# Slot-expert stage of a fused embedding model: a fourth pair of weight buffers, the residual rows loaded last, the last turn's results copied within SBUF

## The chip, the cores and the metric

The kernel runs on one core of a Trainium2 chip. The time is device microseconds of one execution; several executions are measured and their median is given. The profile is of one execution, with times in us from its first instruction (the span's start).

## What is computed

A small model over 32 sequences of 48 tokens (16 image patches, 32 text tokens) of width 192: patch and text embedding, then two layers, each an attention-like part and an expert part. The change touches only the last part, the soft mixture of slot experts (`_L1_ffn_ref`), cut here to what matters (h is the token array, xn its normalised rows):

```python
xn, phin = l2norm(x, 2), scale * l2norm(phi, 0)
logits = einsum('bmd,dnp->bmnp', xn, phin)        # 64 slots n, p = 1
d = softmax(logits, axis=1)                       # over the tokens m
c = softmax(logits over all slots, axis=-1)       # over the slots n
xs = einsum('bmd,bmnp->bnpd', xn, d)
hid = gelu(einsum('bnpd,ndh->bnph', xs, w1) + b1) # w1: 64 x 192 x 768
ys = einsum('bnph,nhd->bnpd', hid, w2) + b2       # w2: 64 x 768 x 192
y = einsum('bnpd,bmnp->bmd', ys, c)
h = h + y
```

Every slot has its own expert, so all of w1 and w2 (2 x 37.7 MB in float32) is read from HBM once.

## The kernel before, in words

The stages run one after another as blocks of their own: `embed`, `prepare`, `attend`, `route`, `routed`, and last `slots` (line 1925), which starts at about 969 us. Only `slots` is changed, and the shape of one DRAM tensor in `build`. SP issues the DMAs of this stage, PE, ACT and DVE compute, POOL clears two parts of `xsT`.

**The start.** SP asks for the constants, then for `xn` (the normalised rows, 1.18 MB, L1979) and `h` (the residual rows, as large, L1980); both come from DRAM token by token, in pieces of 192 floats, 768 bytes. `h` lands in `keep_h_all`, a buffer that all stages share, and is needed only in the last step, where y is added to it. Then SP asks for the weights of the first three turns.

**Weights.** There are TURNS = 16 turns of EPT = 4 experts. A turn has a first part (w1) and a second part (w2) of 2.36 MB each (2304 KB in the profile), laid out so that each of the 128 partitions gets one contiguous row of 18432 bytes. There are WBUFS = 3 pairs of buffers. `load_first(j)` (L1983) and `load_second(j)` (L1986) fill pair j % 3. The order is written out by hand on SP's queue: after three whole pairs it waits for `h_ps` 1 (first product of turn 0 done) and asks for w1 of turn 3; then for each j it waits for `h_ps` j+2 and asks for w1 of turn j+4, waits for `y_sb` j+1 (results of turn j copied out), stores those results (L1999), and asks for w2 of turn j+3.

**Routing weights.** PE makes the logits twice, by slots (`dT`) and by tokens (`C`), from `xT` (in `keep_xT_all`). ACT and DVE make the softmaxes. PE turns `dT` back (L2048; counted by `dt_ps`), DVE masks it by sequence into `Dp` (L2190), and `C` into `Cp` (L2201), after which it raises `c_nrm`. PE makes `xs` from `xn` and `Dp` (L2059), ACT copies it to `xsT` (L2147).

**Turns.** PE runs `first(0)`, then for each j `turned(j)` (L2084), `first(j+1)` (L2071, L2072, L2076), `second(j)` (L2096). DVE copies the first product out (`hidden`), adds the bias (`bias`), copies the result into `yall` (`result`, L2223). ACT applies Gelu (L2152). The result of a turn stands in `yall[:, j, :]` with a partition for each pair of expert and sequence.

**The end.** The last product needs the results with slots on partitions, so they go through DRAM: each turn is stored to `y_dram` (L1999), and when all 16 stores have landed (`y_st`), SP reads them back as `ys`, in the room of w2's buffer 0 (L2004, two DMAs, one for each parity of the sequence, in pieces of 768 bytes). PE turns `Cp` (L2112), ACT copies it to `CT` (L2155), DVE adds the bias b2 to `ys` in four steps (L2235), PE multiplies `CT` by `ys` in eight groups (L2122), and DVE adds each group to `h` (L2240). PE's groups 4 to 7 reuse PSUM banks and wait for DVE's additions 1 to 4. SP stores `h` in two halves, after additions 4 and 8 (L2009).

Of the kernel before, what the change touches and what calls it, by code (L numbers as in the profile page):

```python
# [21 lines left out]
ALU = mybir.AluOpType  # L22
# [1902 lines left out]
def slots(nc, t, keep, h_dram, xn_dram, y_dram, out):  # L1925
# [6 lines left out]
    with ExitStack() as ctx:  # L1932
# [3 lines left out]
        h, xT, ident = keep["h"], keep["xT"], keep["ident"]  # L1936
# [4 lines left out]
        dT, dred = sb("dT", [SLOTS, B, SEQ]), sb("dred", [SLOTS, 2, B])  # L1941
        C, cred = sb("C", [HALF, PAIRS, SLOTS]), sb("cred", [HALF, 2, PAIRS])
        own = sb("own", [HALF, 2])
        Dp, Cp = (sb(n, [HALF, PAIRS, 2, SLOTS]) for n in ("Dp", "Cp"))
        CT = sb("CT", [128, PAIRS, PAIR])
        xsT = sb("xsT", [128, SLOTS // 2, 4, B])
        WBUFS = 3
        w1 = [sb(f"w1{u}", [128, EPT // 2 * 3, SHID]) for u in range(WBUFS)]
        w2 = [sb(f"w2{u}", [128, EPT * HCH, D]) for u in range(WBUFS)]
        b1, b2 = sb("b1", [128, SLOTS, HCH]), sb("b2", [128, D])  # L1950
        hrow, hT = sb("hrow", [128, 2, HALF * 4]), sb("hT", [128, HCH, EPT, B])
        ys = w2[0][:, 0:PAIRS, :]
# [10 lines left out]
        y_turns = y_dram.rearrange("(j e) b d -> j (e b) d", e=EPT)  # L1963
# [3 lines left out]
        def bank(i, rows, cols):  # L1967
            return ps[i][0:rows, 0:cols]

        @block.sync  # L1970
        def _(sp):
            sp.dma_start(phi[:], t["phi"]).then_inc(q["phi_in"], 16)
            sp.dma_start(scl[:], t["phi_scale"].partition_broadcast(HALF)).then_inc(q["phi_in"], 16)
            for dst, src in ((own, "own"), (b1, "slot_b1")):
                sp.dma_start(dst[:], t[src]).then_inc(q["c_in"], 16)
            for bb in range(2):
                sp.dma_start(b2[SLOTS * bb:SLOTS * bb + SLOTS, :], t["slot_b2"]).then_inc(q["c_in"], 16)

            sp.dma_start(xn, xn_dram.rearrange("(r p) d -> p r d", p=PAIR)).then_inc(q["xn_in"], 16)  # L1979
            sp.dma_start(h[:], h_dram.rearrange("(r p) d -> p r d", p=PAIR)).then_inc(q["h_in"], 16)  # L1980

            def load_first(j):
                sp.dma_start(w1[j % WBUFS][:].rearrange("p c n -> p (c n)"), t["slot_w1"][j]).then_inc(w1_ld[j % WBUFS], 16)  # L1983

            def load_second(j):
                sp.dma_start(w2[j % WBUFS][:].rearrange("p c n -> p (c n)"), t["slot_w2"][j]).then_inc(w2_ld[j % WBUFS], 16)  # L1986

            for j in range(WBUFS):
                load_first(j)
                load_second(j)  # L1990

            sp.wait_ge(q["h_ps"], 1)
            load_first(WBUFS)
            for j in range(TURNS):
                if j + 1 + WBUFS < TURNS:
                    sp.wait_ge(q["h_ps"], j + 2)
                    load_first(j + 1 + WBUFS)
                sp.wait_ge(q["y_sb"], j + 1)
# [19 lines left out]
        def _(pe):  # L2018
# [44 lines left out]
            def first(j):  # L2063

                u = j % WBUFS
                pe.wait_ge(w1_ld[u], 16 * (j // WBUFS + 1))
                for c in range(2):
                    cols = slice(SHID // 2 * c, SHID // 2 * (c + 1))
                    for i in range(EPT // 2):
                        x, at = xsT[:, EPT // 2 * j + i], 2 * B * i  # L2070
                        nc.tensor.matmul(ps[c][at:at + B, 0:SHID // 2], x[:, 0, :], w1[u][:, 3 * i, cols], start=True, stop=False)  # L2071
                        nc.tensor.matmul(ps[c][at + B:at + 2 * B, 0:SHID // 2], x[:, 3, :], w1[u][:, 3 * i + 2, cols],  # L2072
                                         start=True, stop=False)
                    for i in range(EPT // 2):
                        x, at = xsT[:, EPT // 2 * j + i], 2 * B * i
                        last = nc.tensor.matmul(ps[c][at:at + 2 * B, 0:SHID // 2], x[:, 1:3, :].rearrange("p k b -> p (k b)"),  # L2076
                                                w1[u][:, 3 * i + 1, cols], start=False, stop=True)
# [10 lines left out]
            def second(j):  # L2088
                u = j % WBUFS
                pe.wait_ge(w2_ld[u], 16 * (j // WBUFS + 1))  # L2090
# [3 lines left out]
                for c in range(HCH):  # L2094
                    for e in range(EPT):
                        last = nc.tensor.matmul(ps[4][B * e:B * e + B, 0:D], hT[:, c, e, :], w2[u][:, HCH * e + c, :],  # L2096
# [31 lines left out]
        def _(act):  # L2128
# [30 lines left out]
        def _(v):  # L2159
# [40 lines left out]
            for bb in range(2):  # L2200
                last = op.tensor_scalar(Cp[:, :, bb, :], C[:], own[:, bb:bb + 1], None, ALU.mult)  # L2201
                ch.mark(last)
            ch.wait()
            op.memset(cred[:, 0, 0:1], 0.0).then_inc(q["c_nrm"], 1)
# [41 lines left out]
def build(nc, t):  # L2246
# [9 lines left out]
    y_dram = dram("y_dram", SLOTS, B, D)  # L2256
# [146 lines left out]
```

## Time and profile before

| | |
|---|---|
| runs | 1206.4, 1200.7, 1205.1 us; median 1205.1 |
| profiled execution | 1204.1 us, its span 1202.4 us |
| busy over the span | PE 809.1 us (67%), DVE 582.9 (48%), ACT 288.4 (24%), POOL 236.7 (20%) |
| SP's DMA queue | 191.8 MB, 44.3% of 16 engines' span |
| slot stage | 968.8 us to the end, 233.6 us |
| in it, from 1024 to 1171 us | DMA share 1.00, 423 GB/s, PE 102.7 us busy |
| after the last weights, 1171.4 us to the end | 31.0 us |

How to read it: the first two rows are times of whole executions; the profiled execution is 1.7 us longer than its span. Busy shares are means over stages with different limits. The last three rows are of the stage that is changed. A DMA share of 1.00 means that all 16 DMA engines of the core were busy throughout.

### The profile page before, as it was taken

The numbers are of one execution on the slowest core, as the hardware profiler recorded it, in microseconds if no ns is written. First come the engines' busy times: TensorE is split into PE (matmuls) and PEld (weight loads), VectorE is DVE, ScalarE is ACT, GpSimd is POOL, SyncE is SP. The second block draws the span as 40 slices with busy tenths as digits, with TensorE's granted clock in tenths as the row PEclk, the third lists the DMA queues.
The fourth block names the chain that finished last, engine by engine and source line by source line (L and its number), as shares of the span: only waits on it lengthen the run. The fifth ranks groups of instructions, "written<-read, shape, count | busy, mean of one in ns | idle before, by whom it ended". The sixth has DMA issues, their size and how long they took to land. (4 is left out here: it accounts for less than half of the span.)

```text
span 1202.4 us, 22840 instructions
## 1 busy us (share of the span) xinstructions
PE 809.1 (67%) x8857; PEld 480.8 (40%) x8857; DVE 582.9 (48%) x1522; ACT 288.4 (24%) x510; POOL 236.7 (20%) x238
## 2 busy tenths in 40 slices
PE   6991996431899996742499868765662178966663
PEld 2451762221677765521245434332331056333232
DVE  7643338987699974888211112232225423322222
ACT  1121334210477771201212211111111123100000
POOL 5001000000111100176000445375704400000000
PEclk8995998785799997765689979876765577988886
DMA  9014020003930000852488899998992289999994
GB/s 308 21 24 102 1 28 26 0 0 85 423 142 2 2 2 17 288 233 69 156 290 262 267 384 392 333 337 262 337 283 81 78 238 381 412 425 428 427 393 96
DMA packets 137898, 241.63 MB, mean 201 GB/s; under 512 B 34688, under 2 KB 108576, under 8 KB 132160
## 3 DMA queue, kind: packets, MB, share of 16 engines
q1 hardware_dynamic: 92160, 191.77, 44.3%
q10 hardware_dynamic: 37696, 32.43, 8.2%
q0 software_dynamic: 7936, 16.00, 4.3%
q8 instruction: 69, 1.13, 0.4%
q14 instruction: 37, 0.30, 0.1%
HBM read 185.75 MB, written 54.39 MB: 200 GB/s over the span
## 5 line engine op out<-in xcount | busy, mean ns | idle before, releaser
L1871 DVE COPY rd_yb<-psO 128x256 f32<-128x256 f32 (+1 forms) x112 | 55.0, 491 | 253.9 <-PE psO L1749 107.9
L1819 ACT ACTIVATE rd_xT<-psT 128x512 f32<-128x512 f32 (+1 forms) x112 | 53.2, 489 | 274.7 <-issue 106.9
L1708 PE MATMUL psT<-keep_ident,keep_h_all 128*128 128x128 f32 x336 | 76.5, 333 | 42.1 <-DMA keep_h_all<-x_slots 30.2
L1651 POOL DMA_INDIRECT rd_got<-f_slots,keep_pos x48 | 47.0, 980 | 137.0 <-DMA f_slots<-rd_yb 122.9
L1708 PEld LDWEIGHTS psT<-keep_ident,keep_h_all 128*128 128x128 f32 x336 | 37.7, 154 | 78.9 <-DMA keep_h_all<-x_slots 31.1
L1123 POOL DMA_INDIRECT x_slots<-keep_oT_all,keep_pos x48 | 47.7, 994 | 84.2 <-DVE keep_pos L1458 69.9
L1651 POOL DMA_INDIRECT rd_got<-r_slots,keep_pos x48 | 49.5, 1031 | 65.5 <-DVE keep_oT_all L1907 40.6
L2096 PE MATMUL pss<-w_s,hT_s 128*32 128x192 f32 x768 | 40.3, 366 | 24.2 <-DMA w_s<-in_slot_w 24.2
L914 PE MATMUL psY<-S,mix 128*96 128x288 f32 x192 | 54.7, 438 | 0.4 <-DVE GX L1039 0.4
L1123 POOL DMA_INDIRECT g_slots<-keep_xT_all,keep_pos x48 | 47.0, 978 | 34.9 <-DVE keep_xT_all L1882 20.9
L2209 DVE COPY hrow_s<-pss 128x384 f32<-128x384 f32 x32 | 16.4, 553 | 76.5 <-PE pss L2076 76.5
L1775 PE MATMUL psO<-rd_wd,rd_xT 128*32 128x192 f32 x384 | 29.7, 435 | 29.3 <-DMA rd_wd<-in_r_know 29.3
L897 PE MATMUL psSc<-keep_qkT,QX 96*48 96x48 f32 x768 | 21.4, 214 | 40.0 <-DVE QX L1033 40.0
L2152 ACT ACTIVATE hT_s<-hT_s 128x768 f32<-128x768 f32 x16 | 13.5, 842 | 141.5 <-DVE hT_s L2217 141.5
L2071 PE MATMUL pss<-w_s,xsT_s 128*32 128x384 f32 x128 | 31.4, 570 | 21.6 <-DMA w_s<-in_slot_w 20.5
L869 POOL TENSOR_TENSOR aq<-keep_kn,keep_qn4c 128x576 f32<-128x576 f32 x16 | 18.4, 1150 | 125.2 <-DVE wq L1047 125.1
L1728 PE MATMUL psO<-keep_fixed,rd_xT 128*32 128x128 f32 (+1 forms) x768 | 39.9, 307 | 4.4 <-ACT rd_xT L1819 3.2
L2096 PEld LDWEIGHTS pss<-w_s,hT_s 128*32 128x32 f32 x768 | 25.9, 122 | 42.1 <-DMA w_s<-in_slot_w 31.8
L914 PEld LDWEIGHTS psY<-S,mix 128*96 128x96 f32 x192 | 32.3, 175 | 19.7 <-issue 7.6
L662 PE MATMUL psf<-wvT,xst 96*48 96x192 f32 x128 | 24.8, 351 | 22.5 <-ACT xst L702 22.5
L247 PE MATMUL psH<-quad,w1g 128*128 128x512 f32 x72 | 35.9, 643 | 4.7 <-DMA side<-in_x_sides 4.7
L1775 PE MATMUL psO<-keep_fixed,rd_xT 128*32 128x192 f32 x384 | 30.1, 441 | 10.3 <-ACT rd_xT L1819 9.6
(358 smaller groups left out, 1696.2 us busy)
## 6 DMA issues: line engine op xcount, KB each, us to landing
w_s<-in_slot_w SPq DMA_DIRECT2D x32, 2304.0 KB, 29.2
rd_wd<-in_f_know SPq DMA_DIRECT2D x124, 96.0 KB
rd_wd<-in_r_know SPq DMA_DIRECT2D x124, 96.0 KB
x_slots<-zeros SPq DMA_DIRECT2D x12, 896.0 KB, 11.9
keep_h_all<-x_slots SPq DMA_DIRECT2D x28, 384.0 KB
r_slots<-rd_yb ACTq DMA_DIRECT2D x28, 384.0 KB
g_slots<-zeros SPq DMA_DIRECT2D x8, 896.0 KB, 21.4
f_slots<-rd_yb ACTq DMA_DIRECT2D x28, 256.0 KB
```

The lines of the kernel that those rows point to most:

```text
L247: return nc.tensor.matmul(psH[m][:], w1g[:, g, part, 128 * m:128 * m + 128], patches(g, part), start=(g == 0 and part == 0), stop=(g == GC ...
L662: last = nc.tensor.matmul(out, xst[:, u, half, SEQ * bb:SEQ * bb + SEQ], wv_[:, half, :], start=(half == 0), stop=(half == 1))
L914: last = nc.tensor.matmul(Yv[:, bb, :], mix[:, k, :], S[k][:, bb, :], start=(k == 0), stop=(k == 1))
L1123: nc.gpsimd.indirect_dma_start(slots_in, bass.IndirectOffsetOnAxis(pos[:, 2 * i + bank, k:k + 1], 0), rows, None).then_inc(scat, 16)
L1651: nc.gpsimd.indirect_dma_start(got[bank][:, i - HT * half, k, :], None, SLOTS_OUT[bank][half], bass.IndirectOffsetOnAxis(pos[:, 2 * i + ba ...
L1708: last = nc.tensor.transpose(psT[n % 4][0:width, at:at + 128], xb[G % ROWBUFS][:, lo:lo + width], ident[:])
L1728: last = nc.tensor.matmul(out[SLOT * s:SLOT * s + SLOT], x[lo:hi, at:at + SLOT], buf[lo:hi, w:w + RANK], start=(i == 0), stop=(i == 1))
L1775: last = nc.tensor.matmul(psO[n % 4][SLOT * s:SLOT * s + SLOT, D * j:D * j + D], xT[n % 4][:, at:at + SLOT], ring[:, D * i:D * i + D], sta ...
L1819: last = nc.scalar.activation(xT[n % 4][:, 0:2 * each], psT[n % 4][:, 0:2 * each], ACT.Copy)
L1871: op.tensor_copy(yb[G % ROWBUFS][:, cols * h:cols * h + cols], psO[n % 4][:, 0:cols]).then_inc(y_sb, 1)
L2071: nc.tensor.matmul(ps[c][at:at + B, 0:SHID // 2], x[:, 0, :], w1[u][:, 3 * i, cols], start=True, stop=False)
L2096: last = nc.tensor.matmul(ps[4][B * e:B * e + B, 0:D], hT[:, c, e, :], w2[u][:, HCH * e + c, :], start=(c == 0), stop=(c == HCH - 1))
```

## The change

Four things are done, all in `slots`.

1. **A fourth pair of weight buffers.** WBUFS is 4. The fourth pair (turns 3, 7, 11, 15) is made of halves: w1 in 9216-byte rows of `keep_h_all` and of a new tensor `w1d`, w2 in a new tensor `w2d` and in `keep_xT_all`. Each load of it is two DMAs. `dT` now lies in `w2d`, so SP waits for `dt_ps` 2 before it asks for w2 of turn 3. `Cp` and `CT` now lie in w1's buffer 0, and DVE makes `Cp` (`own_columns`) after the result of turn 12.
2. **The residual rows last.** `h` lies in w1's buffer 1 and is asked for after everything else, behind the reads of the results.
3. **Results by parity.** `y_dram` is laid out by parity of the sequence; each turn's store is two DMAs of 64 rows of 768 bytes. The results of turns 0 to 14 are read back by two DMAs of 60 partitions with 12288 contiguous bytes each. SP waits for 15 turns' stores only.
4. **The last turn within SBUF.** The results of turn 15 are not stored. Eight DMAs, four issued by SP and four by ACT (ahead of its copies of `CT`), copy them from `yall` to `ys`, each 16 rows of 768 bytes into one partition (12 KB). DVE waits for all ten DMAs into `ys`.

```diff
+        W1C, W2C = EPT // 2 * 3, EPT * HCH
+        last_w1 = (keep["h_all"][:, 0:W1C // 2 * SHID], sb("w1d", [128, W1C // 2 * SHID])[:])
+        last_w2 = (sb("w2d", [128, W2C // 2 * D])[:], keep["xT_all"][:, 0:W2C // 2 * D])
+        dT, dred = last_w2[0][0:SLOTS, 0:B * SEQ].rearrange("p (b m) -> p b m", m=SEQ), sb("dred", [SLOTS, 2, B])
...
-        WBUFS = 3
+        WBUFS = 4
...
+        Cp = w1[0][0:HALF, 0:NP].rearrange("p (r b n) -> p r b n", b=2, n=SLOTS)
+        CT = w1[0][:, NP:NP + PAIRS * PAIR].rearrange("p (r m) -> p r m", m=PAIR)
+        h = w1[1][0:HALF, 0:PAIRS * D].rearrange("p (r d) -> p r d", d=D)
+        ys = w2[0][:, 0:PAIRS * D].rearrange("p (r d) -> p r d", d=D)
...
+        def loads(j):
+            return (j // WBUFS + 1) * (2 if j % WBUFS == WBUFS - 1 else 1)
+        EARLY = EPT * (TURNS - 1)
+        def last_rows(eng, first_expert):
+            eng.wait_ge(q["y_sb"], TURNS)
+            for e in range(first_expert, first_expert + 2):
+                for bb in range(2):
+                    at = SLOTS * bb + EARLY + e
+                    eng.dma_start(ys[at:at + 1, :, :], yall[B * e + bb:B * e + B:2, TURNS - 1, :]).then_inc(q["ys_in"], 16)
...
-            sp.dma_start(h[:], h_dram.rearrange("(r p) d -> p r d", p=PAIR)).then_inc(q["h_in"], 16)
+            def load(whole, halves, src, loaded, j):
+                u = j % WBUFS
+                if u < WBUFS - 1:
+                    sp.dma_start(whole[u][:], src[j]).then_inc(loaded[u], 16)
+                    return
+                n = whole[0].shape[1] // 2
+                for i in range(2):
+                    sp.dma_start(halves[i], src[j][:, n * i:n * i + n]).then_inc(loaded[u], 16)
...
-            for j in range(WBUFS):
+            for j in range(WBUFS - 1):
                 load_first(j)
                 load_second(j)
+            load_first(WBUFS - 1)
+            sp.wait_ge(q["dt_ps"], 2)
+            load_second(WBUFS - 1)
             sp.wait_ge(q["h_ps"], 1)
             load_first(WBUFS)
             for j in range(TURNS):
                 if j + 1 + WBUFS < TURNS:
                     sp.wait_ge(q["h_ps"], j + 2)
                     load_first(j + 1 + WBUFS)
+                if j == TURNS - 1:
+                    break
                 sp.wait_ge(q["y_sb"], j + 1)
-                sp.dma_start(y_turns[j], yall[:, j, :]).then_inc(q["y_st"], 16)
+                for bb in range(2):
+                    sp.dma_start(y_turns[bb][j], yall[bb::2, j, :]).then_inc(q["y_st"], 16)
                 if j + WBUFS < TURNS:
                     load_second(j + WBUFS)
-            sp.wait_ge(q["y_st"], 16 * TURNS)
+            sp.wait_ge(q["y_st"], 2 * 16 * (TURNS - 1))
             for bb in range(2):
-                sp.dma_start(ys[SLOTS * bb:SLOTS * bb + SLOTS, :, :],
-                             y_dram.rearrange("n (r b) d -> b n r d", b=2)[bb]).then_inc(q["ys_in"], 16)
+                sp.dma_start(ys[SLOTS * bb:SLOTS * bb + EARLY, :, :], y_dram[bb][0:EARLY]).then_inc(q["ys_in"], 16)
+            last_rows(sp, 0)
+            sp.dma_start(h, h_dram.rearrange("(r p) d -> p r d", p=PAIR)).then_inc(q["h_in"], 16)
...
                 nc.scalar.activation(hT[:], hT[:], ACT.Gelu).then_inc(q["h_act"], 1)
+            last_rows(act, 2)
...
                 result(j)
+                if j == TURNS - WBUFS:
+                    own_columns()
             bias(TURNS - 1)
             result(TURNS - 1)
-            v.wait_ge(q["ys_in"], 2 * 16)
+            v.wait_ge(q["ys_in"], (2 + 8) * 16)
...
-    y_dram = dram("y_dram", SLOTS, B, D)
+    y_dram = dram("y_dram", 2, SLOTS, PAIRS, D)
```

What is left out of it: PE reads the fourth pair through `piece`, which picks the half, waits for two landings per load of that pair (`loads`), and `own_columns` holds the former lines L2201 to L2204.

## Rows read from the trace of the kernel before

**Rows 1.** Chain of waits, in order of time: start, us, what

```profile
1143.23 3.68 PE pss L2096 x48
...
1147.68 23.69 DMA w_s<-in_slot_w
...
1171.42 2.20 PE pss L2096 x48
...
1173.64 0.37 DVE yall_s L2223
...
1174.03 1.59 DMA y_dram<-yall_s
...
1175.64 0.57 SPq L2004
...
1176.25 9.77 DMA w_s<-y_dram
...
1186.05 0.97 DVE w_s L2235
...
1187.16 7.14 PE pss L2122 x32
...
1194.32 0.55 DVE keep_h_all L2240
```

**Rows 2.** Windows: us, PE, PEld, DVE, ACT, POOL busy, clock, DMA share, GB/s

```profile
974.00:984.00 10.00, 9.19 (x38) 4.13 (x38) 2.12 (x3) 1.77 (x3) 0.00 (x0) 0.83 1.06 218
985.00:1018.00 33.00, 30.49 (x267) 26.65 (x270) 14.29 (x17) 14.36 (x14) 0.00 (x0) 0.82 0.99 419
1018.00:1024.00 6.00, 4.87 (x34) 1.45 (x30) 2.04 (x4) 0.68 (x1) 0.00 (x0) 0.84 0.53 157
1024.00:1171.00 147.00, 102.72 (x1158) 45.35 (x1150) 36.05 (x75) 12.80 (x16) 0.00 (x0) 0.91 1.00 423
```

**Rows 3.** The same view in steps of 2 us around the refill

```profile
1016.00:1018.00 2.00, 2.00 (x8) 0.38 (x12) 0.00 (x0) 0.00 (x0) 0.00 (x0) 0.50 0.95 400
1018.00:1020.00 2.00, 2.00 (x12) 0.30 (x4) 0.00 (x0) 0.00 (x0) 0.00 (x0) 0.51 0.13 55
1020.00:1022.00 2.00, 0.87 (x8) 0.64 (x6) 1.02 (x2) 0.00 (x0) 0.00 (x0) 1.00 0.75 138
1022.00:1024.00 2.00, 2.00 (x19) 0.51 (x20) 1.02 (x2) 0.68 (x1) 0.00 (x0) 1.00 0.70 276
```

**Rows 4.** DMA issues from 958 to the end: KB each, median us to landing

```profile
w_s<-in_slot_w SPq DMA_DIRECT2D x32, 2304.0 KB, 29.2
...
yall_s<-unit_dram SPq DMA_DIRECT2D x1, 1152.0 KB, 8.5
keep_h_all<-h_tok SPq DMA_DIRECT2D x1, 1152.0 KB, 13.3
```

**Rows 5.** DMA issues of the last 35 us

```profile
y_dram<-yall_s SPq DMA_DIRECT2D x2, 96.0 KB, 2.6
```

**Rows 6.** Timeline of the SP queue: start, us taken by the issue

```profile
974.05 4.62 SPq L1983 DMA_DIRECT2D w_s<-in_slot_w  x1
...
1020.27 5.48 SPq L1983 DMA_DIRECT2D w_s<-in_slot_w  x2
...
1168.34 6.01 SPq L1999 DMA_DIRECT2D y_dram<-yall_s  x2
```

**Rows 7.** Timeline of the last two turns, PE and ACT

```profile
1165.73 2.16 PE L2096 MATMUL pss<-w_s,hT_s 128*32 128x192 f32 x48 [0.89 <-DMA w_s<-in_slot_w]
...
1169.79 0.84 ACT L2152 ACTIVATE hT_s<-hT_s 128x768 f32<-128x768 f32 x1 [10.43 <-DVE hT_s L2217]
```

**Rows 8.** Timeline of the routing weights, PE and DVE

```profile
994.88 1.10 PE L2048 MATMUL pss<-keep_ident,dT_s 64*96 64x64 f32 x16 [1.11 <-DVE dT_s L2186]
...
1001.56 1.41 DVE L2201 TENSOR_SCALAR Cp_s<-C_s,own_s 96x1024 f32<-96x1024 f32 x2
```

**Rows 9.** Window of the first stage, loads of x_quads, x_sides and W1

```profile
7.00:13.00 6.00, 2.22 (x10) 0.26 (x2) 5.77 (x9) 2.76 (x1) 4.98 (x10) 1.00 1.00 424
```

More of the change, by code:

```diff
@@ L1934, in sb @@
             return ctx.enter_context(nc.sbuf_tensor(name + "_s", shape, dt))
-        h, xT, ident = keep["h"], keep["xT"], keep["ident"]
+        xT, ident = keep["xT"], keep["ident"]
         yall = sb("yall", [128, SLOTS // EPT, D])
@@ L1962, in slots @@
         XS = ((0, slice(0, 128), all_, 0), (1, slice(128, D), top, 0), (1, slice(0, 64), low, 1), (2, slice(64, D), all_, 1))
-        y_turns = y_dram.rearrange("(j e) b d -> j (e b) d", e=EPT)
+        y_turns = [y_dram[bb].rearrange("(j e) r d -> j (e r) d", e=EPT) for bb in range(2)]
         scope = ctx.enter_context(ExitStack())
@@ L1968, in bank, with piece @@
             return ps[i][0:rows, 0:cols]
+        def piece(whole, halves, u, i, width):
+            if u < WBUFS - 1:
+                return whole[u][:, width * i:width * i + width]
+            n = whole[0].shape[1] // width // 2
+            return halves[i // n][:, width * (i % n):width * (i % n) + width]
+        def loads(j):
[7 more added lines that the diff above has]
+                    eng.dma_start(ys[at:at + 1, :, :], yall[B * e + bb:B * e + B:2, TURNS - 1, :]).then_inc(q["ys_in"], 16)
         @block.sync
@@ L2065, in first @@
                 u = j % WBUFS
-                pe.wait_ge(w1_ld[u], 16 * (j // WBUFS + 1))
+                pe.wait_ge(w1_ld[u], 16 * loads(j))
                 for c in range(2):
@@ L2070, in first @@
                         x, at = xsT[:, EPT // 2 * j + i], 2 * B * i
-                        nc.tensor.matmul(ps[c][at:at + B, 0:SHID // 2], x[:, 0, :], w1[u][:, 3 * i, cols], start=True, stop=False)
-                        nc.tensor.matmul(ps[c][at + B:at + 2 * B, 0:SHID // 2], x[:, 3, :], w1[u][:, 3 * i + 2, cols],
+                        nc.tensor.matmul(ps[c][at:at + B, 0:SHID // 2], x[:, 0, :], piece(w1, last_w1, u, 3 * i, SHID)[:, cols], start=True, stop=False)
+                        nc.tensor.matmul(ps[c][at + B:at + 2 * B, 0:SHID // 2], x[:, 3, :], piece(w1, last_w1, u, 3 * i + 2, SHID)[:, cols],
                                          start=True, stop=False)
@@ L2076, in first @@
                         last = nc.tensor.matmul(ps[c][at:at + 2 * B, 0:SHID // 2], x[:, 1:3, :].rearrange("p k b -> p (k b)"),
-                                                w1[u][:, 3 * i + 1, cols], start=False, stop=True)
+                                                piece(w1, last_w1, u, 3 * i + 1, SHID)[:, cols], start=False, stop=True)
                 last.then_inc(q["h_ps"], 1)
@@ L2089, in second @@
                 u = j % WBUFS
-                pe.wait_ge(w2_ld[u], 16 * (j // WBUFS + 1))
+                pe.wait_ge(w2_ld[u], 16 * loads(j))
                 pe.wait_ge(q["h_act"], j + 1)
@@ L2095, in second @@
                     for e in range(EPT):
-                        last = nc.tensor.matmul(ps[4][B * e:B * e + B, 0:D], hT[:, c, e, :], w2[u][:, HCH * e + c, :],
+                        last = nc.tensor.matmul(ps[4][B * e:B * e + B, 0:D], hT[:, c, e, :], piece(w2, last_w2, u, HCH * e + c, D),
                                                 start=(c == 0), stop=(c == HCH - 1))
@@ L2198, in _, with own_columns @@
             ch.then(op.tensor_tensor(C[:], C[:], spread(cred[:, 1], SLOTS), ALU.mult))
[L2200 to L2204, printed above, removed]
+            def own_columns():
+                for bb in range(2):
+                    ch.mark(op.tensor_scalar(Cp[:, :, bb, :], C[:], own[:, bb:bb + 1], None, ALU.mult))
+                ch.wait()
+                op.memset(cred[:, 0, 0:1], 0.0).then_inc(q["c_nrm"], 1)
             def hidden(j):
```

15 lines of the change are left out of this document (7 added, 8 removed).

## The prediction, made before the changed kernel was run

> **What bounds the kernel now.** I read the chain of waits first, from its end backwards. Its last 23 us (1171.4 to 1194.9) are one serial string: the last w2 lands, PE's second part, DVE's copy, the store, the read back from DRAM, DVE's bias, PE's last product, DVE's last addition. Before that the chain is little else than weight DMAs [rows 1]. The windows say what kind of DMA bound this is: from 1024 to 1171 us the DMA engines are busy throughout and move 423 GB/s, while PE is busy for 102.7 of 147 us [rows 2]. So in this stretch a further buffer brings nothing; only bytes, their rate, and time in which the queue is empty count. Two stretches ahead of it are worse: 974 to 984 us moves only 218 GB/s with the engines fully busy (xn and h, in pieces of 768 bytes), and 1018 to 1024 us moves 157 GB/s [rows 2]. The 2-us windows show the second as a hole: 400, then 55, 138, 276 GB/s [rows 3]. The six first loads are through, and the seventh is asked for only at 1020.27 us, when turn 0's first product is done [rows 6].
>
> I call T the landing of the last w2, now 1171.4 us. The change acts on T (parts 1, 2) and on what follows it (parts 3, 4); the two add up, since nothing that follows T can start before it except the reads counted below.
>
> **Part 1, the fourth pair.** It removes the hole. Without it 6 us at 423 GB/s would have moved 2538 KB, and 157 GB/s moved 942: 1596 KB are missing, or **3.8 us** [rows 2]. Bounds: 1.8 us if only the empty window of 1018 to 1020 closes (55 instead of 423), 4.6 if also the 400 before it and a slow start after it go [rows 3]. Does the queue stay full? Weights start at 979.5 us (below), and w1 of turn 3 is asked for at once. w2 of turn 3 waits for `dt_ps`, which comes at 996 us, the end of the 16 transposes [rows 8]; seven loads of 2.36 MB at 419 GB/s take 39.4 us, until about 1019, so this wait is hidden by 23 us, and nothing else of SP's is due before 1020. The eighth load ends near 1024.5; the ninth is asked for at 1020.3, some 4 us ahead. I take the hole as closed. From then on seven loads are outstanding instead of five, 39 us instead of 29, which is only a longer time to landing [rows 4]. The halves bring eight more DMAs on SP, and the stores by parity fourteen, at under 0.6 us each (the issue of L2004, [rows 1]), in a queue that is 40 us ahead: nothing. Their rows are 9216 instead of 18432 bytes. No row shows that size; rows of 12 KB moved 424 GB/s [rows 9], which is nearest, so I cost it at nothing; the other bound, 768-byte pieces at 218, is a rival below. `Cp` moves 1.4 us of DVE [rows 8] from the start to turn 12, where PE waits for weights anyhow (a turn's 4.8 MB take 11.4 us, and PE is busy 70% of that stretch, [rows 2]); nobody but the last transposes waits for it. That `Cp`, `CT` and `dT` share rooms costs nothing either: each room's last reader is turns ahead.
>
> **Part 2, residual rows last.** In front they cost 1.18 MB at 218 GB/s, **5.4 us** of full queues [rows 2]; xn landed 8.5 us and h 13.3 us after being asked for, 0.6 us apart, so h took 5.4 us by this view too [rows 4]. Weights thus start 5.4 us earlier. The 4.62 us in which SP was held in the first weight issue [rows 6], behind both big row loads, costs nothing before or after, since the engines are full then. The Trainium skill (DMA: Bandwidth & Descriptors, section Specifications) puts line rate at 512 bytes and more; 768-byte pieces at about half the rate of the weights contradict it. By the page h would have cost 2.8 us and the forecast would be 2.6 us longer; I go by the row.
>
> **Order at the end.** w2 of turn 15 is now asked for after the result of turn 12, not 13, so one store fewer precedes it: 98 KB, **0.2 us** off T, and three instead of two stores follow it. T becomes 1171.4 - 3.8 - 5.4 - 0.2 = **1162.0 us**. Between w2 of turns 14 and 15 there are 5.7 us now (1165.7 to 1171.4), and PE, DVE and ACT need 4.9 of them (Gelu ends at 1170.6) [rows 7]. One second part took 3.68 us at the lower clock instead of 2.20 [rows 1]; if it falls there, up to 1 us is lost. I count 0.
>
> **Parts 3 and 4, after T.** Before: T + 2.6 results copied, +4.3 stored, +14.7 read back, +23.5 the last addition ends [rows 1].
> - Stores: turn 14's result exists before T. Now its store, asked for at 1168.34 [rows 6] and queued behind w2, lands 3.6 us later, at T + 0.6 (the last two stores have a median of 2.6, the last 1.6, [rows 1, 5]). With a third store in the queue, 98 KB at 218 GB/s: T + 1.1.
> - Early read: SP asks at T + 1.1 (0.57 us per issue). After the hole, the restart cost 2.0 us of full rate over 4 us [rows 3]; 1.47 MB at 423 GB/s are 3.5 us, and about 0.6 us pass to the landing. That is T + 7.2, against 10.4 us from ask to landing now (0.57 + 9.77, [rows 1]) for 768-byte pieces.
> - Last rows: asked for at T + 2.7 by SP and ACT, four each at up to 0.57 us; they lie behind the early read and move 12 KB each. I give them 0.6 us: T + 7.8 for the tenth landing. ACT's copies of `CT` start 2.3 us later at most, behind these issues, and are needed only at T + 8.8. Nearest row: a store of eight times the size, alone, 1.59 us [rows 1]. Bounds: none at all, or one after the other per queue, 4 x 1.59 from T + 2.7, which is T + 9.1.
> - DVE's four bias steps, 0.97 us each: T + 11.7 [rows 1].
> - h: asked for at T + 5.0, behind all this, data from T + 7 on, 5.4 us, 0.6 to landing: **T + 13.0**. So h is late by 1.3 us: this is what takes the place of the wait removed.
> - DVE's eight additions of 0.55: the fourth at T + 15.2, the eighth at T + 17.4; PE's groups 4 to 7 (7.14/8 = 0.9 us each) start after addition 1 at T + 13.6 and end at T + 17.2, so addition 8 ends at **T + 17.8**.
> Saved: 23.5 - 17.8 = **5.7 us**. Bounds: 8.5 if no row above is late (the chain of now with results at T + 6), 0 if read and h together take as long as the round trip does now.
>
> **Sum.** 3.8 + 5.4 + 0.2 + 5.7 = 15.1 us off the profiled execution's 1204.1 us: 1189.0. The median of the runs stands 1.0 above that execution: **1190 us**.
>
> **Rivals.**
> (a) *Small copies or h end the wait.* The serial price above puts the results at T + 9.1 and h behind them at T + 15.3; or h's small pieces slow down beside ACT's copies. For it: h is 1.3 us late already, and eight 12-KB copies have no row. Against: all their bytes are 0.1 MB. The tail saves 0 to 3.5, the total 9.5 to 13: 1192 to 1196. The same page of the skill (section Bandwidth) calls transfers under 64 KB descriptor-dominated, which speaks for this; no row here shows a 12-KB copy within SBUF.
> (b) *The hole stays.* If the ninth load is asked for too late, or the queue restarts slowly, 3.8 us come back: 1194. Against it: 4 us of backlog.
> (c) *More than forecast.* h hidden, restart quick: the tail saves 8.5, the hole 4.6: 1186 to 1187.
> (d) *The change does nothing where it matters.* The stretch at 423 GB/s is unchanged by any buffer; if the hole only moves (a stall in a later turn) and the tail's gain is lost, part 2 alone is left, in part given back by the late h: 1 to 5 us, 1200 to 1204.
> (e) *Slower: the half rows.* Eight loads go as rows of 9216 bytes. At the rate of the 768-byte pieces (218 GB/s) one takes 10.8 us instead of 5.6, eight 42 us: 1190 + 42 = 1232 us. It decides against the change from 1.9 us per load on, at about 315 GB/s. For it: size matters in this trace, 218 against 423. Against: 12-KB rows run at full rate [rows 9], and 9 KB is far nearer to these.
>
> **How the numbers follow.** A measurement of this kernel tells about 0.5% (6 us) from no change. Forecast (1187 to 1192): 0.62. (a) 0.18, (b) 0.04, (c) 0.08, (d) 0.04, (e) 0.02; 0.02 for small losses of other kinds. Faster by over 0.5%: forecast, (a), (b), (c) and a part of the rest, 0.93. Within 0.5%: 0.04. Slower: 0.03, (e) and half of the unnamed. The range reaches over (a), (b) and (c) with the runs' spread of some 3 us to either side of the median: 1184 to 1197.
>
> **What would show it.** The windows: over 400 GB/s from about 980 us without a gap to T, with no 2-us window under 350. Weight landings: median near 39 us instead of 29.2, 40 issues instead of 32. T at 1162. The chain: after T no second part and no store, but stores of turns 12 to 14, the early read near 6 us, then h ahead of DVE's first addition; its last addition at T + 18. Wrong would be: T above 1166 (a hole, or slow half rows: windows under 400 GB/s where the fourth pair loads), ten landings after T + 9, or h landing after T + 15.

## The result, and the profile after

Over 20 runs of each, the changed kernel has a median of 1195.1 us (1187.8 to 1209.1), the kernel before 1201.9 (1195.8 to 1216.6); the ratio is 0.993 with a 95% interval of 0.9912 to 0.9948. The ratio and its interval leave out one execution of each kernel, the one more than 1.5% above that kernel's fastest. So it is faster by 0.7%, 8 us, where 15 were forecast. The profiled execution took 1195.8 us with a span of 1194.1.

The stages ahead of the changed one differ by a few us from execution to execution, so I count from S, the start of the stage's first DMA (phi, 968.8 us before, 969.7 after), and T, the landing of the last w2. Three numbers describe a run: S to T, T to the results in `ys` (the start of DVE's first bias step), T to the end of DVE's last addition.

| | S to T | T to ys | T to last addition | S to last addition |
|---|---|---|---|---|
| before | 202.6 | 14.7 | 23.5 | 226.1 |
| forecast | 193.2 | 7.8 | 17.8 | 211.0 |
| after | 194.3 | 13.5 | 22.5 | 216.8 |

Each row is one profiled execution; the changed kernel was profiled a second time later (after again, in the last table) and gave 194.3, 13.3 and 23.1. The weight stream did nearly what was forecast (8.2 us of 9.4, unrounded), the tail hardly anything (1.0 us of 5.7). The windows of the changed kernel (us, then PE, PEld, DVE, ACT and POOL busy, the TensorE clock, DMA share, GB/s) answer to [rows 2]:

```profile
974.00:984.00 10.00, 8.43 (x27) 3.25 (x27) 1.09 (x3) 1.99 (x4) 0.00 (x0) 0.82 0.98 273
985.00:1018.00 33.00, 29.29 (x301) 25.74 (x299) 15.20 (x17) 14.60 (x14) 0.00 (x0) 1.00 1.00 424
1018.00:1024.00 6.00, 6.00 (x79) 2.79 (x78) 2.40 (x5) 0.84 (x1) 0.00 (x0) 1.00 1.02 425
1024.00:1163.00 139.00, 98.97 (x1093) 44.50 (x1092) 34.98 (x74) 11.79 (x14) 0.00 (x0) 0.90 1.00 421
1165.00:1180.00 15.00, 6.57 (x69) 5.18 (x70) 2.83 (x4) 1.64 (x4) 0.00 (x0) 0.63 0.94 183
```

The hole is gone: 425 GB/s where 157 stood, and 421 until the last weights; no 2-us window from 982 to 1160 us lies under 385. The first row already holds weights (273 instead of 218). The last row is the tail: the DMA engines are 94% busy and move only 183 GB/s.

The DMA issues from 958 us on (KB each, median us to landing):

```profile
w_s<-in_slot_w SPq DMA_DIRECT2D x24, 2304.0 KB, 31.4
...
y_dram<-yall_s SPq DMA_DIRECT2D x30, 48.0 KB, 28.2
w_s<-y_dram SPq DMA_DIRECT2D x2, 720.0 KB, 7.0
...
w_s<-h_tok SPq DMA_DIRECT2D x1, 1152.0 KB, 9.3
...
w_s<-yall_s SPq DMA_DIRECT2D x4, 12.0 KB, 5.6
w_s<-yall_s ACTq DMA_DIRECT2D x4, 12.0 KB, 5.9
```

The weights' time to landing rose from 29.2 to 31.4 us, not to 39: SP could ask earlier, but is held in its issues. Its timeline shows it (start, us taken by the issues):

```profile
1041.89 4.60 SPq L2039 DMA_DIRECT2D y_dram<-yall_s  x2
...
1048.50 9.77 SPq L2039 DMA_DIRECT2D y_dram<-yall_s  x2
```

Two issues of a 48-KB store take 9.8 us instead of 1.1. It costs nothing that the windows show, since the engines stay full meanwhile. The 7.0 us of the early read and the 5.6 and 5.9 of the copies within SBUF need care: all ten raise one count, `ys_in`, and the profile gives its increments to them in the order of asking, however they were mixed. What is certain is the tenth landing, and the DMA packets in the trace: the 120 rows of 12288 bytes of the early read moved from T + 2.1 to T + 10.7, ACT's small copies, asked for from T + 5.1 on, mostly from T + 8 to T + 11.3. The same holds for these three times in every run below that has small copies beside an early read. The chain of waits at the end answers to [rows 1]:

```profile
1138.13 25.89 DMA keep_xT_all<-in_slot_w
1164.02 0.93 issue
1164.95 3.77 PE pss L2137 x48
...
1168.74 0.37 DVE yall_s L2267
...
1169.13 0.62 ACTq L1995
...
1169.79 0.85 ACTq L1995
...
1170.67 0.63 ACTq L1995
...
1171.33 6.18 DMA w_s<-yall_s
...
1177.53 0.97 DVE w_s L2281
...
1178.64 7.28 PE pss L2163 x32
...
1185.94 0.55 DVE w_s L2286
```

After T (1164.02) the second part starts 0.9 us late, since Gelu has only just ended (at 1164.85), and takes 3.77 us instead of 2.20. ACT then issues its copies, and the fourth one lands 6.18 us later. h does not appear: it landed 17.0 us after T (asked for at 1171.68, 9.3 us), just as DVE ended its bias steps.

### The profile page after: what moved, and what is told of

It is laid out like the page before. It is cut to its first block and busy times, and to the rows that moved or that the text cites. A ratio compares the mean times of both kernels' runs of the same rounds, so it can differ in the third digit from the quotient of the medians.

```text
span 1194.1 us, 22873 instructions
## 1 busy us (share of the span) xinstructions
PE 812.6 (68%) x8857; PEld 484.5 (41%) x8857; DVE 582.7 (49%) x1522; ACT 289.4 (24%) x510; POOL 235.4 (20%) x238
## 5 line engine op out<-in xcount | busy, mean ns | idle before, releaser
L1123 POOL DMA_INDIRECT g_slots<-keep_xT_all,keep_pos x48 | 46.7, 973 | 36.7 <-DVE keep_xT_all L1882 22.6
L2193 ACT ACTIVATE hT_s<-hT_s 128x768 f32<-128x768 f32 x16 | 13.5, 842 | 137.4 <-DVE hT_s L2261 137.4
L2137 PE MATMUL pss<-w_s,hT_s 128*32 128x192 f32 x576 | 32.6, 387 | 18.6 <-DMA w_s<-in_slot_w 18.6
L247 PE MATMUL psH<-quad,w1g 128*128 128x512 f32 x72 | 35.2, 633 | 4.8 <-DMA side<-in_x_sides 4.8
L1775 PE MATMUL psO<-keep_fixed,rd_xT 128*32 128x192 f32 x384 | 29.1, 427 | 13.0 <-ACT rd_xT L1819 12.7
L897 PEld LDWEIGHTS psSc<-keep_qkT,QX 96*48 96x48 f32 x768 | 19.5, 129 | 43.0 <-issue 43.0
## 6 DMA issues: line engine op xcount, KB each, us to landing
w_s<-in_slot_w SPq DMA_DIRECT2D x24, 2304.0 KB, 31.4
g_slots<-zeros SPq DMA_DIRECT2D x8, 896.0 KB, 22.5
```

The lines of the kernel that those rows point to most:

```text
L247: return nc.tensor.matmul(psH[m][:], w1g[:, g, part, 128 * m:128 * m + 128], patches(g, part), start=(g == 0 and part == 0), stop=(g == GC ...
L897: last = nc.tensor.matmul(psS[64 * half:64 * half + SEQ, kind, bb, SEQ * c:SEQ * c + SEQ], rows[:, half, SEQ * bb + 8 * c:SEQ * bb + 8 * c ...
L1123: nc.gpsimd.indirect_dma_start(slots_in, bass.IndirectOffsetOnAxis(pos[:, 2 * i + bank, k:k + 1], 0), rows, None).then_inc(scat, 16)
L1775: last = nc.tensor.matmul(psO[n % 4][SLOT * s:SLOT * s + SLOT, D * j:D * j + D], xT[n % 4][:, at:at + SLOT], ring[:, D * i:D * i + D], sta ...
```

## The experiments

Each is an edit of the changed kernel unless said otherwise. The last table collects their numbers; they are of one profiled execution each, and e2 to e7 were executed only once. The first four ask what makes the tail long.

**e1, the two early reads on two queues.**

```diff
-            for bb in range(2): sp.dma_start(ys[64 bb : 64 bb + 60], y_dram[bb][0:EARLY])
+            sp.dma_start(ys[0:EARLY, :, :], y_dram[0][0:EARLY]).then_inc(q["ys_in"], 16)
+            (ACT, after its last Gelu) act.wait_ge(q["y_st"], 2 * 16 * (TURNS - 1))
+            act.dma_start(ys[SLOTS:SLOTS + EARLY, :, :], y_dram[1][0:EARLY]).then_inc(q["ys_in"], 16)
```

> The second of the two early reads (60 partitions, 12288 bytes each, partitions 64 to 123) is issued by ACT, behind its last Gelu, instead of by SP behind the first; all else as in the changed kernel. There the two reads ran one after the other at about 180 to 210 GB/s although their pieces are 12 KB, and the last of ten landings came 13.5 us after the last weights. Theory P (the half of the partitions): a DMA that writes only 60 or 64 neighbouring partitions is held to about half the rate whatever its pieces; side by side the two halves move at about 400 GB/s, the early read is through some 3.5 us sooner, all ten landings come at 9.5 to 11 us after the last weights, and the time falls by 2.5 to 4 us. Rival Q (the source, y_dram, just written and small, gives no more than 200 GB/s): the rate stays near 200 GB/s and nothing moves by more than 0.5 us.

Measured: the reads landed 8.1 and 8.7 us after their asks, `ys` was in at T + 13.9, the best of the 2-us windows moved 258 GB/s, and the 12-KB rows moved from T + 2.0 to T + 11.6; ratio to before 0.9952 (0.9918 to 0.9986). Writing both halves from two queues does not help. As a test it was weaker than I took it for: it refutes that two queues cure the rate, not that the set of partitions sets it.

**e2, h asked for only when all results are in.**

```diff
             last_rows(sp, 0)
+            sp.wait_ge(q["ys_in"], (2 + 8) * 16)
             sp.dma_start(h, ...)
```

> SP asks for the residual rows only when all ten DMAs into ys have landed, not right behind its small copies. Theory R (the residual rows hold up the small copies' landing: the copies' packets were through about 1.7 us before their landing was seen, and h's pieces flow at that time): the ten landings come 1 to 2.5 us earlier after the last weights, and h then lands 8 to 10 us later than they, so the end is later by 3 to 6 us. Rival (the copies are slow by themselves or behind the early read only): the landings stay at 13.5 us after the last weights, and the end is later by 6 to 8 us.

Measured: `ys` at T + 12.6. The small copies still took 6.0 and 6.2 us. Here the last Gelu ended before T and the results were copied out at T + 4.3; the runs to compare with are after_again and e7, which had them out at T + 4.0 and 4.1 and `ys` at T + 13.3. So 0.7 us are left that h may cost, less than the 1 to 2.5 of theory R: the wait for the copies is in the main not due to h. (The earlier copying out is no part of it: e6 had the results out at T + 2.6 and `ys` only at T + 13.1.) h then ended the wait (T + 20.0), and the last addition came at T + 25.8, 3.3 us later than in the changed kernel: asking for h early is right.

**e3, the tail of the kernel before.**

```diff
-  stores by parity, early read, last_rows, y_st wait for 15 turns
+  sp.dma_start(y_turns[j], yall[:, j, :])            # all 16 turns
+  sp.dma_start(ys[64 bb : 64 bb + 64], y_dram.rearrange("n (r b) d -> b n r d", b=2)[bb])
```

> The changed kernel with the tail of the kernel before: y_dram by sequence, one store per turn, all 16 turns stored, read back by two DMAs of 64 partitions in 768-byte pieces, no small copies; four weight pairs and the residual rows last stay. It prices parts 3 and 4 together. If they are worth what the difference of the two profiles says (last addition 22.5 us after the last weights against 23.5), this one ends 23 to 26 us after the last weights, later than the 23.5 of before if h is now late. Under theory P the 12-KB pieces buy nothing in the read (8 to 8.5 us for 1.57 MB here as well), so all that parts 3 and 4 win is the store and the start ahead of the last turn.

Measured: `ys` at T + 16.7, h at T + 22.0, last addition at T + 26.1. Against the changed kernel's 22.5 parts 3 and 4 are worth 3.6 us. The tail of before ended at 23.5 with h long in and with the second part at full clock (2.20 us against 3.80 here); moving h last and the lower clock ate 2.6 of these 3.6.

**e4, without the early read.** The results of turns 0 to 14 are left out, and DVE waits for eight landings.

```diff
-            for bb in range(2): sp.dma_start(ys[64 bb : 64 bb + 60], y_dram[bb][0:EARLY])
```

> The early read of turns 0 to 14 is left out (ys holds old weights there); the eight small copies, and h behind them, stay. It measures the small copies by themselves. Theory: they are fast alone, 2 to 3 us from ask to landing, and the 6 us in the changed kernel come from sharing rings and engines with the early read and with h: landings at 7 to 8.5 us after the last weights. Rival: copies of 16 rows into one partition are slow in themselves, 5 us or more from ask to landing, landings at 10 us or later.

Measured: the copies landed 2.0 us (ACT) and 2.3 us (SP) after the ask, `ys` was complete at T + 8.5, near the forecast's 7.8 although the results were copied out only at T + 4.0. Then h ended the wait (T + 14.8) and the last addition came at T + 18.9.

```profile
w_s<-h_tok SPq DMA_DIRECT2D x1, 1152.0 KB, 7.8
...
w_s<-yall_s ACTq DMA_DIRECT2D x4, 12.0 KB, 2.0
w_s<-yall_s SPq DMA_DIRECT2D x4, 12.0 KB, 2.3
```

So small copies are quick by themselves, and the early read ahead of them costs 5 us in `ys` and about 4 at the last addition (18.9 against 22.5 and 23.1), where h now ends the wait. What is left is why 1.47 MB take so long.

**e5, part 2 alone on the kernel before.**

```diff
-            sp.dma_start(h[:], ...)      # ahead of the weights
...
             sp.dma_start(ys[...], y_dram...)
+            sp.dma_start(h[:], ...)      # last
```

> The kernel before with one edit: the residual rows are asked for last, behind the read back, still into keep_h_all. It tests part 2 alone. Forecast's step: the last weights land 5.4 us earlier in the stage than the 202.6 us after its first DMA of before, so at about 197.2, if the hole before the fourth turn does not grow; rival: the six first loads are then through 5.4 us sooner while the seventh is still asked for when turn 0 is done, so that the hole only grows by as much, and the last weights land within 1 us of before's 202.6. After the last weights the end is later than the 23.5 us of before by 2 to 3 us, since h is late.

Measured: S to T is 203.6 us, no gain at all. The windows show why:

```profile
976.00:1006.00 30.00, 28.60 (x277) 26.14 (x276) 16.65 (x18) 12.54 (x14) 0.00 (x0) 0.95 1.01 428
1006.00:1016.00 10.00, 8.01 (x40) 4.11 (x40) 0.83 (x2) 3.21 (x3) 0.00 (x0) 0.63 0.11 47
1016.00:1166.00 150.00, 105.69 (x1176) 45.76 (x1176) 37.23 (x78) 13.47 (x16) 0.00 (x0) 0.91 1.00 420
```

The six first loads end some 5 us sooner, the seventh is asked for when turn 0 is done as before, and the hole grows to 10 us at 47 GB/s, 8.9 us of full rate instead of 3.8. After T this run ended at 27.1 us, since the second part took 3.88 us and h was late. Over all, S to the last addition took 230.7 us, 4.6 more than before, of which 1.7 are the slower second part. Part 2 alone wins nothing; that it loses is not shown, since the whole time, 1203.1 us, lies within the spread of the kernel before beside it (1193.9 to 1209.0).

**e6, the hole restored.**

```diff
-            load_first(WBUFS - 1)
             sp.wait_ge(q["dt_ps"], 2)
-            load_second(WBUFS - 1)
             sp.wait_ge(q["h_ps"], 1)
+            load_first(WBUFS - 1)
+            load_second(WBUFS - 1)
             load_first(WBUFS)
```

> The changed kernel, but nothing of the fourth pair (w1 and w2 of turn 3) is asked for before the first product of turn 0 is done. It takes away part 1's effect on the start and keeps all else, so the last weights should land later than the 194.3 us after the stage's first DMA of the changed kernel: by the forecast's step 3.8 us; by the rival that the hole grows when h is no longer ahead of the weights, 7 to 9.5 us, and the two parts are then one effect and not a sum of two.

Measured: S to T is 201.1 us, 6.8 more than with the fourth pair filled early, with the hole from 1008 to 1016 us:

```profile
1008.00:1016.00 8.00, 6.73 (x34) 1.66 (x34) 1.02 (x2) 1.30 (x2) 0.00 (x0) 0.61 0.16 40
```

That is beyond the forecast's 3.8 and just under the rival's range of 7 to 9.5. Together with e5: the 8.2 us won ahead of T belong to the two parts jointly.

**e7, the early read from another source.** It takes rows of w1 in place of the results, which are left out.

```diff
-                sp.dma_start(ys[...], y_dram[bb][0:EARLY])
+                sp.dma_start(ys[...], t["slot_w1"][bb][0:EARLY, 0:PAIRS * D]...)
```

> The two early reads take their 60 rows of 12288 bytes from the w1 array of turns 0 and 1 instead of y_dram (ys then holds weights, so the results of turns 0 to 14 are left out of the output); destinations, sizes and order are those of the changed kernel. Theory Q (the source, y_dram, gives half the rate): the reads move at about 400 GB/s, land 3 to 4 us after the ask instead of 7 to 8, and all ten landings come 2 to 4 us earlier after the last weights. Rival P' (what counts is the destination, half of the partitions in one DMA): 180 to 220 GB/s again and no change. With two queues writing both halves at once the rate had stayed near 250, which speaks for Q.

Measured: 184 to 242 GB/s, 7.2 us to landing, `ys` at T + 13.3. The array that gives 423 GB/s in the stream gives about 200 here, so y_dram is not the cause. Rows of 12 KB moved 424 GB/s elsewhere [rows 9], so their size is not either. What is left is which partitions, and how many, one DMA writes.

**v1, all turns copied within SBUF.** An attempt at a better kernel, from e4.

```diff
-        Dp = sb("Dp", [HALF, PAIRS, 2, SLOTS])
+        dp_ys = sb("dp_ys", [128, PAIRS * D])      # Dp, later ys
...
-                    sp.dma_start(y_turns[bb][j], yall[bb::2, j, :])
+                eight copies of turn j, as last_rows, by SP
-            the early read
...
+                if j == TURNS - 4: sp.dma_start(h, ...)
```

> A version made from the changed kernel: every turn's results, not the last one's only, are copied within SBUF by eight copies of 16 rows (all by SP, in the last turn four each by SP and ACT), into a room of their own that shares with Dp; there is no y_dram, no early read, and h is asked for right behind the last weights, ahead of the copies of turns 12 to 14. Without the early read the small copies took 2.0 to 2.3 us instead of 6, and all were in at 8.5 us after the last weights. Theory: the same here, 8 to 10 us, h is in by 8 us and not waited for, the last addition ends at 16.5 to 19 us after the last weights instead of 22.5, and the time is 4 to 6 us below the changed kernel, 11 to 14 below before (ratio 0.988 to 0.991). Rival: SP's eight issues per turn (5 us) hold up the weight loads in the first, quick turns, or h's pieces hold up the last copies as the early read did, and at most 2 us are won.

Measured: slower than before, 1.0136 (1.0078 to 1.0193). S to T is 216.2 us. The tail was not shortened as in e4 either (`ys` at T + 12.0): SP was still issuing copies of the last turns at 1189.5 us, 10 us after T (1179.6).

```profile
985.00:1018.00 33.00, 29.29 (x265) 20.87 (x267) 12.34 (x17) 12.69 (x12) 0.00 (x0) 0.90 1.00 424
1024.00:1160.00 136.00, 92.62 (x990) 38.85 (x982) 32.26 (x68) 10.11 (x12) 0.00 (x0) 0.85 1.01 378
```

Until the first results 424 GB/s flow, and from then on 378, with the engines full. S to T is 22 us longer than in the changed kernel; some 2 of them are h, which is here asked for ahead of T as in v3 and e8 (196.0 and 196.6). That leaves, as an estimate, 20 us for the 109 copies of 12 KB asked for before T: 0.18 us each, the time of some 77 KB of weights.

**v2, one early read over 120 partitions.**

```diff
-            for bb in range(2): sp.dma_start(ys[64 bb : 64 bb + 60], y_dram[bb][0:EARLY])
+            sp.dma_start(ys[EPT:EPT + 2 * EARLY, :, :], y_dram)      # partitions 4 to 123
-    y_dram = dram("y_dram", 2, SLOTS, PAIRS, D)
+    y_dram = dram("y_dram", 2 * (SLOTS - EPT), PAIRS, D)
```

> The changed kernel with its two early reads made one: y_dram holds 120 rows of 12288 bytes in one piece, and they land in partitions 4 to 123; slots of turn 15 go to partitions 0 to 3 and 124 to 127 (Cp and b2 are laid out to match). Small copies, h and all else stay. 
Measured: 82 to 205 GB/s, 9.3 us to landing, `ys` at T + 15.1; ratio 0.992 (0.9892 to 0.9948), the same as the changed kernel's. By the packets the 120 rows moved from T + 2.0 to T + 12.7, the last four of them alone. This window (T + 4.4 to T + 6.4) is inside the read, when hardly a packet of the small copies moved:

```profile
1164.00:1166.00 2.00, 1.74 (x11) 1.77 (x12) 0.12 (x1) 0.00 (x0) 0.00 (x0) 0.50 0.93 204
```

A DMA that writes 120 of the 128 partitions is as slow as one that writes 60 of them, and theory P'' falls.

**v3, one read over all 128 partitions.**

```diff
-            the early read, last_rows, h behind them
+            sp.wait_ge(q["y_st"], 2 * 16 * TURNS)
+            sp.dma_start(ys, y_dram.rearrange("b n r d -> (b n) r d"))
...
+                if j == TURNS - 4: sp.dma_start(h, ...)
```

> The changed kernel without small copies: all 16 turns are stored to y_dram and read back by one DMA of 128 partitions with 12288 bytes each; h is asked for right behind the last weights. By the same theory the read takes 5 to 6 us from ask to landing (two of 64 partitions took 10.8 in the tail of before), so ys is in 11.5 to 12.5 us after the last weights with the second part at the lower clock, and the last addition ends at 20.5 to 21.5 us, about 1 us before the changed kernel's 22.5. Rival: 14.5 to 16.5 us for ys, end at 24 or later.

Measured: the read took 6.2 us from ask to landing. The windows from 1156 to 1162 us (the last weights with h behind them) and from 1170 to 1172 us (inside the read) show both rates in one kernel:

```profile
1156.00:1162.00 6.00, 1.22 (x16) 0.79 (x20) 0.98 (x2) 0.84 (x1) 0.00 (x0) 0.67 1.05 212
1170.00:1172.00 2.00, 0.00 (x0) 0.00 (x0) 0.00 (x0) 0.00 (x0) 0.00 (x0) 0.50 0.95 387
```

387 GB/s over 128 partitions against about 200 over 60 or 120, with rows of the same 12288 bytes. This read, too, comes after a pause, so v2's rival (reads after a pause are slow) is out. The kernel is not faster (0.9922, 0.9896 to 0.9948): h, 96 partitions wide and asked for right behind the weights, held their last part up (212 GB/s in the first window), S to T is 196.0 us (196.6 in e8, with the same order), and the store of the last turn is back. `ys` came at T + 13.2.

**after_again, the changed kernel without an edit, beside v2 and v3.**

> The changed kernel itself on this chip beside the two versions, for a comparison of the same hour. Both theories: ratio to before 0.991 to 0.995, last weights 194.2 us after the stage's first DMA, ys in 12.6 to 14 us after them.

Measured: ratio 0.9925 (0.9895 to 0.9956), S to T 194.3 us, `ys` at T + 13.3, last addition at T + 23.1. v2 and v3 cannot be told from it.

**e8, v3 with 768-byte pieces.**

```diff
-    y_dram = dram("y_dram", 2, SLOTS, PAIRS, D)
+    y_dram = dram("y_dram", 2, SLOTS, PAIRS, D + 128)
-            sp.dma_start(ys, y_dram.rearrange("b n r d -> (b n) r d"))
+            sp.dma_start(ys, y_dram.rearrange("b n r d -> (b n) r d")[:, :, 0:D])
```

> The version with one read of 128 partitions (v3_dram_one_read), with y_dram's rows padded from 192 to 320 floats, so that the same read comes in 2048 pieces of 768 bytes instead of 128 rows of 12288; nothing else differs. The prediction had put the slow transfers (xn, h, the old read: 190 to 220 GB/s) down to their 768-byte pieces. If pieces are the cause, this read moves at about 200 GB/s and takes 9 to 10 us from ask to landing instead of 6.2. If the set of partitions is the cause (only a DMA over all 128 partitions gives every engine a port of its own), it stays at 350 to 400 GB/s and lands within 7 us.

Measured, in two windows inside the read, and its time to landing:

```profile
1176.00:1178.00 2.00, 0.00 (x0) 0.00 (x0) 0.00 (x0) 0.00 (x0) 0.00 (x0) 0.50 0.92 287
1178.00:1180.00 2.00, 0.00 (x0) 0.00 (x0) 0.00 (x0) 0.00 (x0) 0.00 (x0) 0.50 1.10 339
```

```profile
w_s<-y_dram SPq DMA_DIRECT2D x1, 1536.0 KB, 7.9
```

339 GB/s in small pieces. The landing, 7.9 us, is past the 7 that the theory gave and well short of the other's 9 to 10: pieces cost 1.7 us against v3's 6.2 (12-KB rows, same partitions); two reads of 64 partitions in the same small pieces take 10.4 from the first ask to the last landing [rows 1]. The set of partitions is the larger cause, the piece size a smaller one.

Two things stay open. 64 partitions in 768-byte pieces are slow and 64 is a multiple of the 16 engines, but 60 and 120 are not; whether v2 is slow for its uneven count of rows or for where they lie was not tried (a read of 12-KB rows over 64, 96 or 112 partitions would tell). And e8 differs from the old read also in being one DMA instead of two.

| | S to T | T to ys | T to last addition | S to last addition |
|---|---|---|---|---|
| e1, two queues | 194.0 | 13.9 | 23.7 | 217.7 |
| e2, h after results | 194.5 | 12.6 | 25.8 | 220.3 |
| e3, tail of before | 194.4 | 16.7 | 26.1 | 220.5 |
| e4, no early read | 193.8 | 8.5 | 18.9 | 212.7 |
| e5, h last alone | 203.6 | 17.0 | 27.1 | 230.7 |
| e6, hole restored | 201.1 | 13.1 | 22.6 | 223.7 |
| e7, read from weights | 194.2 | 13.3 | 23.2 | 217.4 |
| v1, all within SBUF | 216.2 | 12.0 | 21.3 | 237.6 |
| v2, one read of 120 | 194.2 | 15.1 | 23.9 | 218.1 |
| v3, one read of 128 | 196.0 | 13.2 | 22.1 | 218.1 |
| after again | 194.3 | 13.3 | 23.1 | 217.4 |
| e8, v3 in small pieces | 196.6 | 14.9 | 23.4 | 220.0 |

## Why the prediction was half right

**The bound: right.** Only bytes, rate and an empty queue count ahead of T. The stretch that was full stayed at 421 to 424 GB/s, halves of 9216 bytes included, so rival (e) is out, and the hole is closed, so rival (b) is out. The whole time, 1195.1 us, lies in the range (1184 to 1197) but above the forecast of 1187 to 1192, and with some luck: the kernel before also ran 3 us faster in this comparison than the 1205.1 us that the sum started from, and on that base the ratio gives 1196.7.

**Parts 1 and 2: right in sum, wrong as a sum.** Forecast 9.4 us (3.8 for the hole, 5.4 for h, 0.2 for a store), measured 8.2. But I summed them as separate terms; e5 shows that h moved last gains nothing by itself, since the hole takes it all, and e6 that without an early fill of the fourth pair the hole costs 6.8 us once h is gone. The step that failed is the independence of two terms that end in the same wait, for turn 0's first product; the sum came out because both parts were made at once. Part 1 with h still in front was not run, so how much it would win alone stays open; 3.8 us is what the windows of before give at most there [rows 2].

**More loads outstanding: a side claim that failed.** Seven loads and 39 us to landing were forecast; it is 31.4, and the timeline shows SP held in its issues. It changed no time here. In v1, where SP had eight copies per turn to issue, it was held in issues until after T.

**Parts 3 and 4: the step "1.47 MB at 423 GB/s are 3.5 us" failed.** The ask came when forecast (T + 1.1), but the engines then moved some 200 GB/s, the last of its packets moved at T + 10.7 where its landing was forecast for T + 7.2, and the copies behind landed at T + 13.5 instead of 7.8. By the signs that the prediction named itself (ten landings after T + 9, h after T + 15) its account of the tail is wrong. I had seen slow transfers with 768-byte pieces beside fast ones with long rows, and put the difference down to the pieces, so that 12-KB rows had to be fast. The row I leaned on [rows 9] and the weights were all 128 partitions wide; xn and h (96) and the old read (64) were not. The two properties went together in every row, and only the experiments separate them: long rows over 60 or 120 partitions are slow (e7, v2), short pieces over 128 are fairly fast (e8). With this falls what the prediction made of its 768-byte rows, and the larger part of its objection to the rule that it quotes there: over 128 partitions such pieces moved up to 339 GB/s against 387 with 12-KB rows.
The Trainium skill has this rule (SBUF — State Buffer, section "Door 1: The DMA port swizzle"): the rate of a DMA depends on how many of SBUF's 16 ports its partitions reach, partitions 0 to 63 reach half of them and 64 to 127 the other half, and, under "Can I just issue two DMAs to hit both halves?", only one transfer over all 128 partitions reaches all. It speaks against this change's early read, and I had missed it. By its asymptote of 218 GB/s for 0..63, as an estimate, the early read is 6.8 us instead of 3.5 and the forecast 3.3 us longer. The runs agree with it where a DMA writes one half or all: about 200 GB/s over 60 partitions (e7), at best 258 with two queues (e1), 387 over 128 (v3). They do not agree with the count of ports in v2: by the page's table partitions 4 to 123 reach all 16 ports, and the read still moved about 200. Only the narrower sentence, one transfer over all 128, covers it, and why is not shown here.

**The second part: two small misses.** I counted 0 for the lower clock between the last two loads. Turn 14's second part fell into it, Gelu ended 0.8 us after T, and the last second part took 3.77 us (granted clock 0.66 from 1166 to 1170 us, against 1.00 in the same place before). The results were thus copied out at T + 5.1, not T + 2.6. It cost almost nothing: e6, with the second part at 2.20 us and the results out at T + 2.6, had `ys` at T + 13.1 and the last addition at T + 22.6, since the early read ahead of the copies was not through. It counts more in the tail of before, a serial one that happened to be profiled with the fast second part; e5 and e3, with the slow one, have `ys` at T + 17.0 and 16.7 instead of 14.7. Against these the new tail gains over 3 us up to `ys`, not 1.2. In eleven of the twelve experiments this last part took 3.5 to 4.1 us, in one (e6) 2.20; before it took 2.20. It does not hang on the fourth pair: e5, with three pairs, had it too (3.88), e6, with four, had not. What sets the clock in this place was not tried.

**The small copies: asked for one after the other, late because of what was ahead.** Rival (a) gave the place (small copies end the wait) and nearly the size (9.5 to 13 us saved in all; it is 9.2 in the stage), at a chance of 0.18. Its reason was wrong: alone they take 2.0 to 2.3 us (e4), and the rest is the time behind the half-rate read. That h might slow them holds for 0.7 us at most (e2). h itself came at T + 17.0, 4 us later than forecast, at the moment when DVE needed it.

## What to carry to other kernels

When two transfers of a trace differ in rate, list all that differs between them (pieces, partitions, source, neighbours) before giving the rate to a third; here the number of partitions, not the piece, made most of it, and one DMA over all 128 partitions was the only fast form of those tried. Savings that end in the same wait are not terms of a sum: moving a load out of the front of a saturated queue is worth nothing unless something is there to fill the end of it. And a short copy asked for behind a long read on the same DMA engines, from another queue too, costs what is left of the long one, so its own duration is no price for it.

## What was not expected of the hardware

- A read into partitions 4 to 123 in one DMA is as slow as two into 60 each: from its ask to its last packet 11.7 us for 1.47 MB, 204 GB/s in a window with hardly a small copy in it, against 6.2 us to landing for 1.57 MB into 128 (v2, v3).
- Copies of 16 pieces of 768 bytes into one partition are cheap alone (2.0 us) and dear in a full stream, about 0.18 us of all engines each, an estimate (v1, 424 to 378 GB/s). Whether the single destination partition or the number of DMAs does it was not tried.
- SP is held in the issue of a DMA when much is outstanding, up to 9.8 us for two 48-KB stores (4.6 in the row before, 1.1 when little is outstanding), so the fourth pair lengthened the weights' time to landing only from 29.2 to 31.4 us (33.4 and 35.2 for the halves of w1).
- None of the three versions beats the changed kernel. By e4 at most about 4 us lie in the early read; a form of it with the rate of v3 and without its late store was not found.
